# Layer 0's preparation merged into the block of its batch loop, squares and cubes of L first

## The edit

There is now one block. Its parts are these. The loads are spread over two queues: the five small ones are issued by ScalarE, the adjacency comes in four pieces, and the first two batches are loaded from DRAM straight to Xf. VectorE does the powers of the weight matrix (RV) before it forms L. GpSimd rounds L and subtracts two of its four low halves; the masks move from GpSimd to VectorE. The copy LTf is gone: LT is rounded out of PSUM. The chain for Pj takes eight long operations in place of 36 short ones, and one scaling with 1/j!. The row sums that the bias needs of L times Y are formed on VectorE (#Y), against a row made by four matmuls, in place of 32 narrow matmuls. The first two steps of the pipeline have lists of their own: in FIRST all squares (#q) and cubes (#c) stand ahead of the first pair, and so do the masks (#m, #i), degrees (#t, #i) and bias (#b); SECOND holds the scaling and transposing of the adjacency (#D, #A) between the stages of the second pair. The clearing of the semaphores and the barrier stand behind the loop.

```diff
-def layer0_setup(nc, ctx, m, ins, bank):
...
+        FIRST = {
+            "PE": order("#q0 #q1 #q2 #q3 #t0 #t1 #c0 #c1 #Y0 #c2 #t2 #t3 #c3 y y y y y y g g g g g g g g"),
+            "ACT": order("#q0 #Y0 #q1 #q2 #P0 #q3 #t0 #t1 h h #c0 #c1 #c2 #t2 #t3 #c3 y y y y y y"),
+            "DVE": order("#P7 #P6 #q0 #P5 #P4 #P3 #q1 #P2 #P1 #P0 #P8 #q2 #q3 #m0 #m1 #P9 #c0 #Y0 #c1 #b1 "
+                         "#c2 #b2 #m2 #m3 #c3 #i0 y y y y y y g g g g g g g g"),
+        }
+        SECOND = order("h h y z z N y z z y A #D0 p p g #A0 p g g p g y #A1 z z y z z y p p #A2 g g n p p #A3 g g a")
...
         def _(sp):
-            with sp.Fori(0, groups) as g:
+            for t in range(NT):
+                sp.dma_start(A[:, t], ins["adj"][t * P:t * P + P]).then_inc(a_in[t], 16)
+            for bb in range(GB):
+                sp.dma_start(Xf[bb][:], ins["x"][bb].rearrange("(t p) d -> p t d", p=P)).then_inc(x_st[bb], 16)
...
+            with sp.Fori(1, groups) as g:
...
         @block.scalar
         def _(act):
+                act.dma_start(al[:], ins["L0_gnn_alpha_train"].rearrange("(t p) -> p t", p=P)).then_inc(al_in, 16)
+            act.dma_start(w_sb[:], ins["L0_gnn_w"]).then_inc(w_in, 16)
...
+            for q in range(NT):
+                act.copy(LT[0][:, q], LT_BANKS[q][:]).then_inc(c_LT, 1)
...
         def _(pool):
...
+            for t in range(NT):
+                pool.wait_ge(v_L, NT + t + 1)
+                pool.tensor_copy(Lr[0][:, t], L[:, t]).then_inc(p_Lh, 1)
+            for t in range(2):
+                pool.wait_ge(p_Lh, t + 1)
+                pool.tensor_tensor(Lr[1][:, t], L[:, t], Lr[0][:, t].bitcast(F32), ALU.subtract).then_inc(p_Ll, 1)
...
         def _(dve):
...
+            for k, scales in enumerate(((1.0,), (1.0 / 2,), (1.0 / 6, 1.0 / 3), (1.0 / 70, 1.0 / 35, 1.0 / 15, 1.0 / 5))):
+                dve.wait_ge(t_R, k + 1)
+                first = (7, 6, 4, 0)[k]
+                for n, f in enumerate(scales):
+                    dve.tensor_scalar(RV[:, first + n], bank[k % 2][:, n * D:n * D + D], f, None, ALU.mult).then_inc(v_R, 1)
+
+            dve.wait_ge(v_col, 4)
+            for t in range(NT):
+                s = slice(t * P, t * P + P)
+                dve.wait_ge(a_in[t], 16)
+                dve.tensor_scalar(L[:, t], A[:, t], c_c[:, t:t + 1], None, ALU.mult).then_inc(v_L, 1)
...
+                    elif what == "#P" and k < 8:
+                        dve.wait_ge(c_Q, 3)
+                        dve.wait_ge(v_R, 9)
+                        dve.wait_ge(v_P, 7 - k)
+                        dve.scalar_tensor_tensor(out=flat(Pf[:, 0:k + 1]), in0=flat(RV[:, 8 - k:9]),
+                                                 scalar=DT * factorial(k), in1=flat(Pf[:, 0:k + 1]),
+                                                 op0=ALU.mult, op1=ALU.add).then_inc(v_P, 1)
...
+                    elif what == "#m":
+                        dve.wait_ge(c_AT, k + 1)
+                        dve.tensor_scalar(m.mask_ji[:, k], psum_g[k % 2][:], 0.0, MASKED, ALU.is_equal,
+                                          ALU.mult).then_inc(v_mji, 1)
+                    elif what == "#Y":
+                        dve.wait_ge(t_Yr, 1)
+                        dve.wait_ge(c_AT, 2)
+                        for t in range(NT):
+                            dve.wait_ge(v_Y2, t)
+                            dve.tensor_tensor_reduce(out=dY[:].rearrange("p t d -> p (t d)"), in0=bank[7][:], in1=L[:, t],
+                                                     scale=1.0, scalar=0.0, op0=ALU.mult, op1=ALU.add,
+                                                     accum_out=Y[:, 1, t:t + 1]).then_inc(v_Y2, 1)
...
+                    elif what == "#i":
+                        dve.tensor_scalar(flat(m.mask_ij[:]), flat(A[:]), 0.0, MASKED, ALU.is_equal, ALU.mult).then_inc(v_mij, 1)
...
+                        dve.tensor_reduce(deg[:, 0], A[:], AX.X, ALU.add).then_inc(v_deg, 1)
...
+                    elif what == "#D":
+                        dve.wait_ge(t_AT, NT)
+                        dve.wait_ge(v_mij, 1)
...
+                        dve.wait_ge(p_dinv, 1)
+                        for t in range(NT):
+                            dve.tensor_scalar(A[:, t], A[:, t], dinv[:, t:t + 1], None, ALU.mult).then_inc(v_As, 1)
...
         def _(pe):
...
+            for k, (r, out) in enumerate(C_BANKS):
+                if k == 2:
+                    pe.wait_ge(c_Q, 3)
+                pe.matmul(out, bB[:], flat(r), start=True, stop=True).then_inc(t_cB, 1)
+            pe.wait_ge(v_LT, NT)
+            pe.wait_ge(p_Ll, 2)
+            pe.wait_ge(v_Ll, 2)
...
+    nc.clear_and_free_semaphores(sems)
+    nc.all_engine_barrier()
```

More of the change, by code:

```diff
@@ L547, in sb @@
             return own.enter_context(nc.sbuf_tensor(name, shape, dt))
+        sems = []
         def sem(name):
-            return own.enter_context(nc.semaphore(name))
+            sems.append(nc.alloc_semaphore("l0_" + name))
+            return sems[-1]
+        LT = [sb("LT_hi", [P, NT, N], F32R), sb("LT_lo", [P, NT, N], F32R)]
+        L2T = [sb("L2T_hi", [P, NT, N], F32R), sb("L2T_lo", [P, NT, N], F32R)]
+        L3T = [sb("L3T_hi", [P, NT, N], F32R), sb("L3T_lo", [P, NT, N], F32R)]
+        Pj = [sb("Pj_hi", [P, 9, D], F32R), sb("Pj_lo", [P, 9, D], F32R)]
+        bias = sb("bias_field", [P, NT, BABY, D])
         Xf = [sb(f"Xf{k}", [P, NT, D]) for k in range(GB)]
@@ L560, in layer0, with in_G @@
         norm = Norm(nc, own, m, "n0")
+        A = sb("A", [P, NT, N])
+        L = nc.alloc_sbuf_tensor_at("L", [P, NT, N], F32, offset=z_at)
+        Lr = [nc.alloc_sbuf_tensor_at("L_" + h, [P, NT, N], F32R, offset=m.ah_at + k * 4 * NT * N)
+              for k, h in enumerate(("hi", "lo"))]
+        scratch = [g_at]
+        def in_G(name, shape):
+            t = nc.alloc_sbuf_tensor_at(name, shape, F32, offset=scratch[0])
+            words = 1
+            for n in shape[1:]:
+                words *= n
+            scratch[0] += 4 * words
+            return t
@@ new lines, in layer0 @@
+        RV = in_G("RV", [P, 9, D])
+        Pf = in_G("Pf", [P, 9, D])
+        cB = in_G("cB", [P, 9, D])
+        w_sb = in_G("w_sb", [P, D])
+        fc = in_G("fc", [P, D])
+        wT = in_G("wT", [P, D])
+        wTs = in_G("wTs", [P, D])
+        bB = in_G("bB", [P, P])
+        ones = in_G("ones", [P, P])
+        dY = in_G("dY", [P, NT, P])
+        junk = in_G("junk", [P, N])
+        d_col = sb("d_col", [P, 1])
+        b_col = sb("b_col", [P, 1])
+        al = sb("al", [P, NT])
+        ea = sb("ea", [P, NT])
@@ new lines, in layer0 @@
+        col = sb("col", [P, 5, NT])
+        coef = sb("coef", [P, 9])
+        Y = sb("Y", [P, 2, NT])
+        diag = sb("diag", [P, NT])
+        deg = sb("deg", [P, 4, NT])
+        dinv = sb("dinv", [P, NT])
+        c_c, c_d = col[:, 0, :], col[:, 1, :]
+        a_in = [sem(f"a_in{t}") for t in range(NT)]
+        al_in = sem("al_in"); w_in = sem("w_in"); d_in = sem("d_in"); b_in = sem("b_in"); fc_in = sem("fc_in")
+        x_in = sem("x_in")
+        pool_c = sem("pool_c"); ident_b = sem("ident_b")
@@ L575, in layer0, with order @@
         psum_y, psum_g, psum_h = bank[0:3], bank[3:5], bank[5:7]
-        P_of = [p[:].rearrange("p (g i) d -> p g i d", i=BABY) for p in m.Pj]
+        P_of = [p[:].rearrange("p (g i) d -> p g i d", i=BABY) for p in Pj]
         block = own.enter_context(nc.Block())
         STAGE = dict(h=0, y=0, g=0, z=1, p=1, n=1, a=1, N=2, A=2)
-        ORDER = []
-        for what in ("h h y z z N y z z y A p p g p g g p g y z z y z z y p p g g n p p g g a").split():
-            ORDER.append((what, sum(w == what for w, _ in ORDER)))
+        def order(text):
+            items = []
+            for word in text.split():
+                what, k = (word[:2], int(word[2:])) if word[0] in "#" else (word, sum(w == word for w, _ in items))
+                items.append((what, k))
+            return items
@@ L587, in four, with order_of, powers_bank @@
+        SECOND = order("h h y z z N y z z y A #D0 p p g #A0 p g g p g y #A1 z z y z z y p p #A2 g g n p p #A3 g g a")
+        def order_of(s, engine):
+            return FIRST[engine] if isinstance(s, int) and s == 0 else SECOND if isinstance(s, int) and s == 1 else ORDER
         def four(u):
             return zf[:, 2 * u:2 * u + 2].rearrange("p t (b d) -> p (t b) d", b=GB)
+        def powers_bank(first, last):
+            return [(RV[:, 0:4], first[0][:, 0:4 * D]), (RV[:, 4:8], first[1][:, 0:4 * D]), (RV[:, 8:9], last)]
@@ L605, in _, with high @@
             act.sem_inc(z_hi, CREDIT * 2 * NT)
+            act.wait_ge(al_in, 16)
+            act.activation(ea[:], al[:], ACT.Exp, scale=-1.0).then_inc(exp_a, 1)
+            act.wait_ge(pool_c, 3)
+            act.wait_ge(b_in, 16)
+            act.activation(bB[:], ones[:], ACT.Copy, scale=b_col[:]).then_inc(c_bB, 1)
+            act.wait_ge(t_LT, 1)
+            for q in range(NT):
```

(156 more changed lines are left out.)

412 lines of the change are left out of this document (102 added, 310 removed).

## The program it belongs to

```python
# b, n, d = 16, 512, 128; adj is 512 x 512
h = einsum('bnd,ed->bne', x, fc_in_w) + fc_in_b
alph = sigmoid(alpha_train)[:, None]
w_eff = w * clip(d, 0, 1) @ w.T
dt = 1 / 8
def euler_step(h):
    ax = einsum('nm,bmd->bnd', adj, h)
    return h + dt * (alph * 0.5 * (ax - h) + h @ w_eff - h + x)
# eight times, then x = layernorm(x + h)
# layer 1:
A_norm = adj + eye(n)
deg = sum(A_norm, 0) + sum(A_norm, 1) - diagonal(A_norm)
A_hat = A_norm * dinv[:, None] * dinv[None, :]     # dinv = rsqrt(deg)
# layers 2 and 3: mask = where(adj == 0, -inf, 0)
```

## The kernel as it stood

| what | value |
|---|---|
| time, median of 3 runs | 1071.14 us |
| the profiled execution's own time | 1072.38 us |
| its span in the profile | 1070.6 us |
| TensorE busy in the span | 921.4 us (86%) |
| VectorE busy | 665.1 us (62%) |
| ScalarE busy | 493.8 us (46%) |
| GpSimd busy | 396.4 us (37%) |

### Its profile

One profiled execution on the slowest core, in us unless ns is written; L12 is line 12 of the kernel. 1 busy time (PEld: TensorE's weight loads), 2 busy tenths in 40 slices (PEclk: granted clock), 3 DMA queues, 4 the chain that ended last, 5 costly groups with the idle time before them and its releaser, 6 DMA issues. The chain is left out here.

```text
span 1070.6 us, 20972 instructions
## 1 busy us (share of the span) xinstructions
PE 921.4 (86%) x6044; PEld 655.9 (61%) x6060; DVE 665.1 (62%) x2050; ACT 493.8 (46%) x878; POOL 396.4 (37%) x423
## 2 busy tenths in 40 slices
PE   2868999999999769974379999999999974999994
PEld 2657999999999758831235445545544422666673
DVE  7862455455545446554356777777777613898884
ACT  2211212121212116563245777777777542777662
POOL 5000011101110100002136777777878652344554
PEclk7979999999999979987568999999999986999998
DMA  7000000000000000000023333332333410011111
GB/s 201 1 29 11 21 10 21 11 20 10 20 10 0 1 11 0 0 1 24 3 60 77 74 89 71 76 87 63 87 76 72 90 30 3 11 29 29 29 29 30
DMA packets 33402, 40.64 MB, mean 38 GB/s; under 512 B 6608, under 2 KB 16464, under 8 KB 33360
## 3 DMA queue, kind: packets, MB, share of 16 engines
q1 hardware_dynamic: 33360, 40.13, 15.2%
HBM read 5.91 MB, written 4.19 MB: 9 GB/s over the span
## 5 line engine op out<-in xcount | busy, mean ns | idle before, releaser
L1266 DVE CUSTOM_DVE_ANT_0 junk<-bank,mask_ij 128x512 bf16<-128x512 f32 x256 | 166.7, 688 | 83.8 <-PE bank L1346 82.3
L1144 POOL TENSOR_TENSOR half_sum<-prob 128x1024 f32<-128x1024 f32 x64 | 152.1, 2384 | 14.3 <-ACT prob L1207 13.6
L1207 ACT ACTIVATE prob<-wide 128x1024 f32<-128x1024 f32 x128 | 125.3, 1017 | 38.1 <-PE wide L1363 37.9
L619 ACT CAST yT<-wide 128x512 fp32r<-128x512 f32 x48 | 28.2, 587 | 217.5 <-PE wide L722 162.7
L642 POOL TENSOR_TENSOR Xr<-Xf,Xr 128x512 fp32r<-128x512 f32 x16 | 20.3, 1290 | 184.5 <-ACT Xr L614 184.5
L1346 PE MATMUL bank<-qkT 32*128 32x512 f32 x256 | 67.5, 522 | 20.4 <-DVE mx L1266 17.6
L508 POOL TENSOR_SCALAR n_rstd<-n_aggr 128x4 f32<-128x4 f32 x32 | 6.5, 204 | 198.1 <-DVE n_aggr L501 186.2
L58 PE MATMUL bank<-z,L3T_hi 128*128 128x256 f32 x256 | 73.9, 289 | 6.3 <-DVE z L680 6.3
L1359 PE MATMUL wide<-qk_st 128*128 128x512 f32 x256 | 77.2, 424 | 0.7 <-ACT prob L1207 0.3
L1682 PEld LDWEIGHTS bank<-Wh,pr 128*128 128x128 f32 x512 | 61.1, 196 | 23.8 <-issue 19.9
L1682 PE MATMUL bank<-Wh,pr 128*128 128x129 f32 x512 | 65.3, 282 | 10.9 <-ACT pr L1550 10.9
(11 more groups left out here) (260 smaller groups left out, 2331.5 us busy)
## 6 DMA issues: line engine op xcount, KB each, us to landing
qk_st<-qkT SPq DMA_DIRECT2D x192, 128.0 KB, 2.4
Xf<-X SPq DMA_DIRECT2D x16, 256.0 KB, 2.3
out_dram<-rc SPq DMA_DIRECT2D x16, 256.0 KB, 2.3
A<-in_adj_dram SPq DMA_DIRECT2D x1, 1024.0 KB, 5.2
qk_st<-neg_row SPq DMA_DIRECT2D x64, 2.0 KB
mask_q<-mask_ji SPq DMA_DIRECT2D x16, 32.0 KB, 1.8
w<-in_L_gnn_W_dram SPq DMA_DIRECT2D x2, 128.0 KB, 2.2
W<-in_L_gnn_W_dram SPq DMA_DIRECT2D x1, 192.0 KB, 2.4
```

The costliest lines, as they stand in the source:

```text
L1144: pool.tensor_tensor(flat(half_sum[h][:]), flat(prob[bp][h][:, 0:2]), flat(prob[bp][h][:, 2:4]), ALU.add).then_inc(h_sum, 1)
L1207: act.activation(flat(prob[bp][h][:, 2 * half:2 * half + 2]), wide[half][:], ACT.Exp, scale=SCALE).then_inc(t_exp, 1)
L1266: dve.tensor_tensor_reduce(out=junk[hh][:], in0=bank[4 + hh][:], in1=m.mask_ij[:, i], scale=1.0, scalar=3.0 * MASKED, op0=ALU.add, op1=ALU ...
```

## On the chip

The edit saved 1.5% of the run time.

The changed kernel took 1056.33 us (median of four runs, 1052.90 to 1057.45), the kernel before 1071.76 us beside it. The ratio is 0.985, with a 95% interval of 0.9823 to 0.9877, and the medians lie 15.4 us apart, 1.4%. The prediction was 1051 us, 1044 to 1059.

A forecast was written before the change was run, and what follows sets the result against it. Up to the first pair a chain across engines was taken as the bound, behind it TensorE, busy without a gap. 1071.1 - 22.5 (first pair's lead) + 2.4 (second step) = 1051 us, range 1044 to 1059.

The forecast's parts named there:

- the lead at the first pair's end: Last G of the first pair near 85 us where it was 107.9, 22 to 23 us earlier.
- what the second step gives back: Second pipeline step: the adjacency's transposes and their handoffs cost about 2 to 3 us of the lead.
- two tiny VectorE operations: Preparation: operations of 5.87 and 6.84 us beside GpSimd's masks shrink to tenths with the masks later on VectorE.
- begin the pair near 52 us: TensorE's start of the first pair, 23 us earlier, with the 7.64 us of barrier and staging gone.
- VectorE's last items: End of VectorE's preparation: some 7 us behind the last cube; y's low halves near 64 us, TensorE waits some 5.
- The first square: Preparation: first square near 23.5 us where it was 30.91, 7.4 us earlier.
- The weight powers ahead of L: Preparation: the powers, now ahead of L, take back some 6 us.
- a shorter road from L to the first square: Preparation: a shorter road to LT helps bring the first square near 23.5 us; no size of its own.
- the forecast's fear that those roundings would stretch VectorE's work: Part of the strongest way to slower, over 22 us in all, ending near 1076 us; chance of slower 0.02.
- From the first square to the last cube: Preparation: 28 us where it took 36.7, without narrow matmuls, powers and coefficients in between; some 8 us earlier again.
- the forecast's terms: First pair: low halves of y near 64 us, all six y 6 us more, eight g 12.5 us.

The follow-up runs named there:

- the changed kernel's second trace: The changed kernel, unchanged, run and traced again on the chip of the other runs; median 1052.02 us, ratio 0.9821 to the kernel before.

## Afterwards

### Why the prediction was right, and where it missed

The kernel before took 1071.8 us and the changed one 1056.3 us, 1.4% less; 1051 us were forecast, within 1044 to 1059. The direction and the range held. Of the sum, the lead at the first pair's end held (21.9 us, where 22 to 23 were forecast); what the second step gives back did not.

**The main cause: GpSimd's masks no longer hold up VectorE ahead of L.** The forecast said that two tiny VectorE operations of 5.87 and 6.84 us would shrink to tenths once GpSimd's two masks of 7.1 us were gone. With nothing but the masks moved to VectorE, the kernel before took 1060.5 us, 11.5 us less (ratio 0.9881, 0.9856 to 0.9905). Those operations then took 0.28 and 0.17 us, L was begun at 8.7 us and not at 20.6, and layer 0 ended at 375.4 us instead of 385.4. What a mask holds is narrower than every VectorE operation. With one mask put back on GpSimd at the start of the changed kernel, VectorE operations that read PSUM kept their 0.29 us under it, and layer 0 ended no later. With one 128x4 tensor_scalar from SBUF to SBUF moved under that mask, it took 6.03 us in place of 0.17, ending when the mask did, and layer 0 ended 4.0 us later. An operation that stands behind a held one is booked as long too: the scaling out of PSUM behind it showed 2.68 us. Nor was every tensor_scalar from SBUF held: in the kernel before, one of 128x1 took 0.15 us under the first mask. The Trainium skill, page SBUF — State Buffer, section Who interferes with whom, says that VectorE and GpSimd share a pair of ports that one instruction holds to its end, and that copies, casts and tensor_scalar of VectorE can want it. By that rule the tiny operation waits out the mask, and these traces agree (6.03 us, to 0.02 us of the mask's end). The Trainium skill, page VectorE: DVE Perf Modes, section Why PSUM operands drop a tier, says that a PSUM operand keeps an instruction out of the mode that needs both SBUF read ports. The 0.29 us of the PSUM readers agree with it.

**The second cause: the first pair overlaps the end of the preparation.** The forecast let TensorE begin the pair near 52 us, with VectorE's last items holding the low halves of y until 64 us. They came at 53.3 and 63.4 us; TensorE waited 4.7 us, where 5 had been forecast, and ran at a granted 0.52 in the five microseconds from 65. With the first pair loaded and begun only behind the preparation and the rest as in the changed kernel, TensorE idled 12.6 us ahead of it, layer 0 ended 9.5 us later (376.2 us for 366.6), and the kernel took 1058.2 us instead of 1052.0.

**The whole gain, in parts.** At the first pair's end the masks account for 9.9 us (its last G ends at 98.1 us and not at 107.9 when they alone are moved), and the overlap for 8.8 (85.0 for 93.8 us). The 4.3 us between are the rest of the rewrite: 0.8 us by which TensorE begins the pair earlier, and 3.5 within the pair, where two waits of TensorE of 1.40 us for y went with the new order of its stages. Behind the first pair about 4 to 5 us go back to the adjacency's work in the second step: with the masks alone moved, 277.4 us lie between the second pair's first y and the layer's end, and 281.7 to 282.5 in the kernels with the rewrite. So at the layer's end 10.0 us of the masks and 9.5 of the overlap make up the distance from 385.4 to 366.6 us, and the rest of the rewrite nets -0.8. No run has the overlap without the rewritten preparation, so what the overlap would be worth alone is not shown. The 366.6 us are those of the changed kernel's second trace; with its first the gain is 17.6 us, so the parts are good to about one microsecond.

**The first square was put too early.** The forecast put it at 23.5 us, and it came at 25.8. The weight powers ahead of L were priced at 6 us; from the start of the first product (8.45 us) to the start of L (15.52 us) they took 7.1. The forecast also counted on a shorter road from L to the first square. It gave no figure, but L's old start of 20.6 us, less 12.3 for the two shrunken operations and with 6 for the powers, leaves 9.2 us to the 23.5. From L's start the road took 10.3 us, where it had taken 10.4 (20.56 to 30.91). On this road VectorE's four corrections of L's diagonal, which read two operands in SBUF, took 1.84 us beside GpSimd's roundings, for 1.14 before; that is what came of the forecast's fear that those roundings would stretch VectorE's work. From the first square to the last cube it was 27.7 us, where 28 had been forecast.

**The first pair's end came out better than its terms.** The last G ended at 86.0 us, for about 85. But the forecast's terms, low halves at 64 us, 6 us for y and 12.5 for the eight g, add up to 82.5. The y took 10.9 us from 63.4 on (the last low half ended at 74.3), as three of them need 8.2 us even at full clock (2.72 us each) and part of them ran at half clock; the g then took 11.7. That the total fits owes something to luck.

**The step that failed: what the adjacency's work costs in the second step.** The forecast gave back 2 to 3 us for it. The lead was 21.9 us at the second pair's first y and 17.6 us at the layer's end, so 4.4 us were given back with rounding (21.92 - 17.56). Of these, 1.7 lie in the second step itself, which holds the adjacency's work, and did not go away when two of the transposes were moved within it. Another 1.9 come a step later; the last 0.7 were lost behind that, and where is open. ScalarE does the adjacency's last high half before it rounds x for the third step, so GpSimd subtracts x's low half at 121.2 us, ahead of the norm's root that VectorE needs. With the last two transposes moved forward in the second step, the third step had its 17.8 us back, where it had 19.7, and layer 0 ended at 364.3 us, 1.5 us sooner after the second pair's start than in the changed kernel. The forecast had counted the transposes and their handoffs within that step and not what they delay on ScalarE and GpSimd for the next one.

**From layer 0's gain to the time.** The rest of the program, untouched, has a span of 685.2 us in the trace of before and of 679.0 to 688.3 us in the others. Eight runs of the changed kernel lie between 1047.7 and 1057.5 us; the two fastest had a mean granted clock of 0.946. Two traces show where such a difference can arise, in layers whose program is the same: between 540 and 560 us the granted clock was 1.00 in the changed kernel and 0.80 in the one with a mask put back, between 880 and 920 us it was 1.00 and 0.88, and the rests were 679.0 and 687.6 us. So 17.6 to 18.8 us at layer 0's end became 15.4 us of median in the first comparison and 19.9 in the second. The median lies 5.3 us above the forecast: 2.0 are what the second step gave back beyond 2.4, 0.6 the lead of 21.9 for 22.5, 0.7 the slower kernel before (1071.8 for 1071.1), and 2.1 the part of layer 0's gain that the median does not show. What sets the clock off in some executions stays open.

### What to carry to other kernels

When a tiny operation of VectorE takes microseconds in a profile, compare its end with the end of a long GpSimd operation; if they agree, look whether it or the operation ahead of it runs from SBUF to SBUF, and move either one. Moving the long ones alone brought more here (10.0 us at the layer's end) than all the rest of the change (7.6 to 8.7). When two blocks are merged, ask what can overlap: find what the first work of the second block waits for on the slowest list (here 7 us of masks and degrees on VectorE). Work slipped into a pipeline's step must be followed on every engine's list into the step after, not only on the busiest.

### What the runs showed of the hardware that had not been expected

- A mask of 128x2048 from fp32 to bf16 (two operations in one tensor_scalar) takes 7.10 us on GpSimd and 1.22 us on VectorE. GpSimd rounds four tiles of 128x512 to fp32r in 2.46 us, so it is the mask's operation that is slow there, and not all one-input work.
- A tensor_scalar of fp32 on VectorE took 0.29 us out of PSUM and 6.03 us out of SBUF (128x4) under the same mask of GpSimd, and one of 128x1 out of SBUF 0.15 us under such a mask. What spared the one of a single column was not tested.
- The changed kernel spreads over 0.9% (1047.7 to 1057.5 us in eight runs, of which four stood beside seven of the kernel before: 1047.7 to 1055.8, or 0.8%), and those seven lie within 0.5% (1070.4 to 1075.4). The changed kernel with its first pair held back had four runs within 1.2 us.
